# Four attention layers on one core: the wide layers' probabilities are transposed in 32x32 blocks by VectorE and put in place by transfers

## The edit

In wide steps PE no longer transposes. VectorE's `turn` transposes the divided probabilities in 32x32 blocks within SBUF, one slot after the scores; SyncE stores that tile (256 KB) to a scratch tensor in device memory and, after the next slot's store, loads it back with the blocks carried to other partitions (pieces of 512 bytes). `weigh` waits for that load and reads `pt` with a stride. The ring of raw probabilities falls from four to two in wide steps, the other two buffers hold the turned blocks, and `pt` has four buffers where `probsT` had two. Narrow steps keep the PE transposes. SyncE's list is unrolled by slots to put its other loads between these transfers, and small one-time tensors move into `pt`, `o_h` and a common tile to make room.

```diff
-        probsT = sb("probsT", [P, 2, 4, T])
+        pt = sb("pt", [P, 4, 4 * T])
...
+        blocks = [probs[:, 2 + r, :, :].rearrange("p h t -> p (h t)") for r in range(2)]
+        scratch = nc.dram_tensor("scratch", [4, P, 4 * T], F32)
...
+            def blocks_store(s, u):
+
+                sp.wait_ge(turned, 8 * s + u + 1)
+                wait(sp, pt_loaded[u % 4], 16 * (2 * s + u // 4))
+                sp.dma_start(scratch[u % 4], blocks[u % 2]).then_inc(blocks_out[u % 2], 16)
+
+            def pt_load(t, s, u):
+
+                sp.wait_ge(blocks_out[u % 2], 16 * (4 * s + u // 2 + 1))
+                if t == LAST_AT and u < 4:
+                    sp.wait_ge(o_ready, 4 * NARROW_AT if u < 2 else 4 * LAST_AT)
+                else:
+                    wait(sp, o_ready, 4 * t + u // 2 - 1)
+                sp.dma_start(pt[:, u % 4, :].rearrange("p (i r) -> p i r", i=4),
+                             scratch[u % 4].rearrange("(i l) (j r) -> (l j) i r", i=4, j=4))\
+                  .then_inc(pt_loaded[u % 4], 16)
...
+            def step(t, s, g, layer, prv):
...
+                for u in range(SLOTS):
+                    blocks_store(s, u)
+                    if u:
+                        pt_load(t, s, u - 1)
+                    elif prv == "wide":
+                        pt_load(t - 1, s - 1, 7)
+                    if u == 3 and t < 4 * G - 1:
+                        load_cv(0 if last else g + 1, 0, (v_ready, 4 * s + 3))
+                    if u == 5 and t < 4 * G - 1:
+                        load_cv(0 if last else g + 1, 1, (v_ready, 4 * s + 4))
...
-            def weigh(k, jj, kind, e, v_count):
-
-                wait(pe, pt_copied, 2 * k + 2)
+            def weigh(k, jj, kind, e, v_count, s):
+
+                if kind == "wide":
+                    for b in range(GB):
+                        u = 2 * jj + b
+                        pe.wait_ge(pt_loaded[u % 4], 16 * (2 * s + u // 4 + 1))
+                else:
+                    wait(pe, pt_copied, 2 * k + 2 - 8 * NARROW_AT)
...
-                                           v_sb[:, b, at:at + HD], probsT[:, b, h, :], start=True, stop=True)
+                                           v_sb[:, b, at:at + HD],
+                                           pt[:, (2 * jj + b) % 4, :].rearrange("p (i g q) -> p g i q", i=4, g=4)[:, h],
+                                           start=True, stop=True)
...
-                    if not (prv is None and u < TLAG):
+                    if (cur if u >= TLAG else prv) == "narrow":
                         transposes(n - TLAG, (u - TLAG) % 8)
...
+                ring = u % 2 if kind == "wide" else u % 4
                 scale = -1.0 if kind == "wide" else 1.0
                 for h in range(4):
-                    last = act.activation(probs[:, u % 4, h, :], ps_s[u % 2][:, h * T:(h + 1) * T], ACT.Exp,
+                    last = act.activation(probs[:, ring, h, :], ps_s[u % 2][:, h * T:(h + 1) * T], ACT.Exp,
...
+            def turn(n, s, u, prv):
+
+                wait(dve, norm_done, n + 1)
+                wait(dve, blocks_out[u % 2], 16 * (4 * s + u // 2))
+                if prv == "narrow" and u < 2:
+                    dve.wait_ge(pt_ready, 8 * (LAST_AT - NARROW_AT) - 1 + u)
+                dve.transpose(blocks[u % 2].rearrange("p (j h q) -> p j h q", j=4, h=4),
+                              probs[:, u % 2, :, :].rearrange("p h (l j) -> p j h l", j=4)).then_inc(turned, 1)
...
+                    if u and cur == "wide":
+                        turn(n - 1, s, u - 1, prv)
+                    elif not u and prv == "wide":
+                        turn(n - 1, s - 1, 7, None)
...
-                    if not (prv is None and u < TLAG):
+                    if (cur if u >= TLAG else prv) == "narrow":
                         pt_copy(n - TLAG, (u - TLAG) % 8, 4 * t + (u - TLAG) // 2)
```

More of the change, by code:

```diff
@@ L76, in build_program @@
         ones = sb("ones", [P, P])
[L78 to L82, removed]
         bias = sb("bias", [P, WIDE, T])
-        bo_sb = sb("bo_sb", [P, WIDE])
-        nw_sb = sb("nw_sb", [P, 1])
-        eps_sb = sb("eps_sb", [P, 1])
+        small = sb("small", [P, 16 + B])
+        bo_sb, nw_sb, eps_sb = small[:, 0:WIDE], small[:, 4:5], small[:, 5:6]
+        gate, low_rows, inv, root = small[:, 6:7], small[:, 8:10], small[:, 10:10 + GB], small[:, 16:16 + B]
         nw_h, nw_l = sb("nw_h", [P, 8, P], F32R), sb("nw_l", [P, 8, P], F32R)
@@ L93, in build_program @@
         result_sb = sq
[L94 to L99, removed]
+        once = pt[0:ROWS, 2:4, :].rearrange("p r n -> p (r n)")
+        once_r = o_h[0:ROWS].rearrange("p e a t -> p (e a t)")
+        alpha = once_r[:, 0:T]
+        sel = once_r[:, T:4 * T].rearrange("p (l t) -> p l t", l=WIDE)
+        iota_i = once[:, 4 * T:5 * T].bitcast(mybir.dt.int32)
+        iota_f = once[:, 5 * T:6 * T]
+        rows_sb = once[:, 6 * T:7 * T + 4]
+        tok_i = once[:, 7 * T + 8:7 * T + 12].bitcast(mybir.dt.int32)
+        tok_f = once[:, 7 * T + 16:7 * T + 24].rearrange("p (k c) -> p k c", k=2)
+        blocks = [probs[:, 2 + r, :, :].rearrange("p h t -> p (h t)") for r in range(2)]
+        scratch = nc.dram_tensor("scratch", [4, P, 4 * T], F32)
         x_raw = sq[:, :]
@@ L138, in build_program @@
         pt_copied = sem("pt_copied")
+        turned = sem("turned")
+        blocks_out = [sem("blocks_out0"), sem("blocks_out1")]
+        pt_loaded = [sem(f"pt_loaded{r}") for r in range(4)]
         o_ready = sem("o_ready")
@@ L236, in raw @@
             if layer == 0 and c == 2:
-                return probsT[:, :, :, :].rearrange("p r h t -> p (r h t)")[:, 0:CHUNK]
+                return pt[:, :, :].rearrange("p r n -> p (r n)")[:, 0:CHUNK]
             turn = (c + (c > 2)) % 2 if layer == 0 else c % 2
@@ new lines, in next_chunk, with next_wo @@
+            def next_chunk(layer, c, s):
+                sp.wait_ge(q_ready, 4 * s + c + 1)
+                sp.wait_ge(k_ready, 4 * s + c + 1)
+                load_chunk(layer + 1, c)
+            def next_wo(layer, part, s):
+                sp.wait_ge(y_ready, 4 * s + part + 1)
+                load_wo(layer + 1, part)
+            def step(t, s, g, layer, prv):
+                before_last = t in (G - 2, NARROW_AT - 2)
+                last = t in (G - 1, NARROW_AT - 1)
+                after_first = t in (0, G, LAST_AT)
+                for u in range(SLOTS):
[8 more added lines that the diff above has]
+                        load_cv(0 if last else g + 1, 1, (v_ready, 4 * s + 4))
+                    if before_last and u == 4:
+                        next_chunk(layer, 0, s + 1)
+                    if before_last and u == 6:
+                        next_chunk(layer, 1, s + 1)
+                    if last and u in (0, 2):
+                        next_chunk(layer, 2 + u // 2, s)
+                    if last and u == 3:
+                        load_chunk(layer + 1, 4)
+                    if last and u == 5 and layer == 0:
+                        load_chunk(layer + 1, 5)
+                    if last and u == 6:
+                        next_wo(layer, 0, s)
+                    if t == G and u == 0:
+                        next_wo(0, 1, s - 1)
+                    if after_first and u in (2, 4):
+                        if t == G:
+                            sp.wait_ge(y_ready, 4 * (s - 1) + u // 2 + 2)
+                        load_wo(layer, 1 + u // 2)
+                    if layer == 2 and u == 6 and g >= 2:
+                        store(g - 2)
@@ L372, in _ @@
             load_chunk(0, 5)
[L373 to L392, removed]
             def store(g):
@@ L397, in store @@
                              result_sb[:, step_cols(g)].rearrange("p (b c) -> p b c", b=GB)).then_inc(stored, 16)
-            for b in range(GB):
-                load_cv(1, b, (v_ready, 8 * G + 3 + b))
-            with sp.Fori(2, G) as g:
-                for b in range(GB):
-                    load_cv(g, b, (v_ready, 4 * g + (8 * G - 1 + b)))
-                store(g - 2)
+            for s in range(2 * G):
+                step(s, s, s % G, s // G, "wide" if s else None)
+            pt_load(NARROW_AT - 1, 2 * G - 1, 7)
+            next_wo(1, 1, 2 * G - 1)
+            for g in range(1, G + 1):
+                for b in range(GB):
+                    load_cv(g % G, b, (nv_ready, g))
+            load_chunk(2, 5)
+            for g in range(G):
+                step(LAST_AT + g, 2 * G + g, g, 2, "wide" if g else "narrow")
+            pt_load(4 * G - 1, 3 * G - 1, 7)
             for g in range(G - 2, G):
@@ L432, in _, with norm @@
                 clear(k[0:64, :, 1, :])
-            def norm(n, ring):
+            def norm(n, u, ring):
                 wait(pool, rden_ready, n + 1)
-                p = probs[:, ring, :, :]
-                pool.tensor_tensor(p, p, rden[:, ring, :].unsqueeze(2).to_broadcast([P, 4, T]), ALU.mult)\
+                p = probs[:, u % ring, :, :]
```

(63 more changed lines are left out.)

## What the kernel has to compute

```python
q = hidden_states @ Wq                 # 16 heads of 64
k = encoder_hidden_states @ Wk
v = encoder_hidden_states @ Wv
...
logits = jnp.einsum('bhqd,bhkd->bhqk', q, k) * scale
logits = logits + col_bias[None, None, :, :]
probs = jax.nn.softmax(logits, axis=-1)
out = jnp.einsum('bhqk,bhkd->bhqd', probs, v)
out = out.transpose(0, 2, 1, 3).reshape(B, HW, HEADS * HEAD_DIM)
out = out @ Wo + bo
out = out + residual
```

## Baseline

| | before |
|---|---|
| median of 3 runs | 943.74 us (941.83 to 944.35) |
| the profiled execution: its time, its span | 943.5 us, 941.7 us |
| busy over the span: PE, PEld | 888.0 us (94%), 804.3 us (85%) |
| busy over the span: DVE, ACT, POOL | 783.5 us (83%), 696.5 us (74%), 286.4 us (30%) |
| chain that ended last | PE 57%, DVE 28%, issue 9%, ACT 5% |
| transfers | 32.06 MB, mean 34 GB/s |

### One profiled run, no edit

How to read it: one execution, slowest core, us unless ns; L and a number is a source line. 1 busy time by engine, 2 the same in 40 slices (tenths; PEclk the granted TensorE clock), 3 DMA queues, 4 the chain that set the end, 5 groups by cost and what they waited for, 6 DMA issues and landing times.

```text
span 941.7 us, 25482 instructions
## 1 busy us (share of the span) xinstructions
PE 888.0 (94%) x7617; PEld 804.3 (85%) x7617; DVE 783.5 (83%) x2926; ACT 696.5 (74%) x2683; POOL 286.4 (30%) x284
## 2 busy tenths in 40 slices
PE   5899999999999999999999878877899999999996
PEld 5799999999999999999999766666699999999995
DVE  6898888888899888888887888888888888888885
ACT  5787777777788777777777787787887777777773
POOL 3132222222222222222222444443532222222221
PEclk9999999999999999999999999999999999999999
DMA  8110000000231000000011100010100110000000
GB/s 259 63 30 24 22 11 11 22 22 14 62 91 41 13 12 22 22 11 11 22 56 62 53 24 23 24 45 23 46 24 13 29 30 11 17 28 28 11 17 13
DMA packets 52111, 32.06 MB, mean 34 GB/s; under 512 B 3568, under 2 KB 50256, under 8 KB 52048
## 3 DMA queue, kind: packets, MB, share of 16 engines
q1 hardware_dynamic: 51824, 31.21, 11.2%
q10 hardware_dynamic: 224, 0.05, 0.0%
HBM read 13.42 MB, written 1.05 MB: 15 GB/s over the span
## 4 chain that ended last, share of the span: by engine, by line
PE 57%; DVE 28%; issue 9%; ACT 5%; DMA 0%; DVEq 0%; ACTq 0%
PE ps_t L607 9%; PE ps_o L621 7%; DVE probsT L1154 5%; DVE ps_s L1138 5%; ACT probs L889 5%; DVE k_l L1094 5%; PE ps_k L487 3%; PE ps_k L486 3%; PE ps_k L488 3%; PE ps_s L488 3%; PE ps_s L487 3%; PE ps_s L486 3%; PE ps_v L486 3%; PE ps_v L487 3%; PE ps_v L488 3%
## 5 line engine op out<-in xcount | busy, mean ns | idle before, releaser
L889 ACT ACTIVATE probs<-ps_s,nmax 128x128 f32<-128x128 f32 x1024 | 362.4, 368 | 216.1 <-DVE nmax L1138 185.6
L438 POOL TENSOR_TENSOR probs<-probs,rden 128x512 f32<-128x512 f32 x256 | 266.2, 1040 | 641.0 <-DVE rden L1149 641.0
L1138 DVE CUSTOM_DVE_ANT_0 ps_s<-ps_s,bias 128x128 f32<-128x128 f32 x768 | 199.9, 322 | 83.6 <-issue 80.8
L889 ACT ACTIVATION_READ_ACCUMULATOR probs<-ps_s,nmax 128x1 f32 x1024 | 210.9, 206 | 0.0
L1154 DVE COPY probsT<-ps_t 128x512 f32<-128x512 f32 x256 | 174.8, 683 | 17.7 <-PE ps_t L607 15.7
L607 PE MATMUL ps_t<-ident,probs 128*128 128x128 f32 x1024 | 166.4, 286 | 6.3 <-DVE probsT L1154 5.7
L607 PEld LDWEIGHTS ps_t<-ident,probs 128*128 128x128 f32 x1024 | 115.6, 144 | 37.6 <-issue 24.7
L1094 DVE TENSOR_TENSOR k_l<-ps_k,k_h 64x512 fp32r<-64x512 f32 x192 | 131.3, 684 | 1.3
L486 PE MATMUL ps_k<-c_l,w_h 128*128 (+1 forms) x384 | 116.7, 304 | 4.4 <-ACT w_h L813 2.5
L844 ACT ACTIVATE k_h<-ps_k 64x512 fp32r<-64x512 f32 x192 | 113.8, 593 | 6.7 <-PE ps_k L488 5.5
L486 PE MATMUL ps_s<-k_l,q_h 128*128 128x256 f32 x384 | 109.5, 285 | 2.7 <-DVE c_l L1041 2.7
(11 more groups left out here) (148 smaller groups left out, 1941.6 us busy)
## 6 DMA issues: line engine op xcount, KB each, us to landing
cv_h<-c_h SPq DMA_DIRECT2D x64, 128.0 KB, 2.2
cv_l<-c_l SPq DMA_DIRECT2D x64, 128.0 KB, 2.2
w_raw<-in_wv SPq DMA_DIRECT2D x6, 512.0 KB, 4.0
w_raw<-in_wk SPq DMA_DIRECT2D x11, 256.0 KB, 2.7
wo_raw<-in_wo SPq DMA_DIRECT2D x12, 128.0 KB, 2.1
w_raw<-in_wq SPq DMA_DIRECT2D x11, 128.0 KB, 2.9
v_sb<-in_ctx_in SPq DMA_DIRECT2D x2, 512.0 KB, 5.6
sq<-in_x SPq DMA_DIRECT2D x4, 256.0 KB, 6.5
```

What stands on the lines that cost most here:

```text
L438: pool.tensor_tensor(p, p, rden[:, ring, :].unsqueeze(2).to_broadcast([P, 4, T]), ALU.mult)\
L889: last = act.activation(probs[:, u % 4, h, :], ps_s[u % 2][:, h * T:(h + 1) * T], ACT.Exp, scale=scale, bias=nmax[:, u % 4, h:h + 1], accu ...
L1138: last = dve.tensor_tensor_reduce(sc, sc, bias[:, layer, :], 1.0, FAR, ALU.add, ALU.min, nmax[:, u % 4, h:h + 1])
```

## Measured

Run time went up by 0.88%.

The changed kernel takes 951.74 us (median; 950.17 to 953.14, 4 runs) against 943.77 us: ratio 1.0088, 95% interval 1.0075 to 1.0100. It is 8 us slower. Its profiled execution spans 951.3 us.

A forecast was written before the change was run, and what follows sets the result against it. The prediction took TensorE as the limit in wide layers, with VectorE becoming as tight. From 943.77 us, 96 pairs x 0.6 = 58 us less and about 5 us more at the end gave 891 us, range 865 to 930.

The forecast's parts named there:

- a block transpose of the same 512 columns, which I take at 0.6 to 0.8 us: On VectorE in wide layers: each 683 ns copy from PSUM becomes a block transpose of 0.6 to 0.8 us.
- VectorE's share of a pair: VectorE's work per head pair in wide layers: 99.91/120 x 7.74 = 6.4 us, said not to get lighter.
- a transpose of 1.4 us: On VectorE: a block transpose this long would by itself eat nearly the whole gain; slower had chance 0.15 overall.
- the same gain: Over all 96 pairs of the 24 wide steps: 0.6 us less per pair, 58 us in all.
- 7.1 us per pair: Wide layers: expected time of a head pair after the change, in place of 7.74 us before.
- 6.7 us of work per pair: TensorE in wide layers: what is left per pair without its transposes; at most 99 us could go.
- a loop that runs from one block's transpose over its load and its weighing back to a transpose: Wide layers: about 10.5 us plus the load, for two pairs, so 7.0 us per pair.
- the 1.03 that the transposes were priced at: TensorE in wide layers: two groups of four transposes per pair, 0.59 and 0.44 us, which the change takes off.
- the named danger: Transfers in wide layers: a 6 us load would make a pair 8.2 us, the kernel about 990; slower overall 0.15.
- 3.5 were forecast: A 256 KB load in wide layers: 3.5 us with 512-byte pieces and the store ahead, against 2.7 us before.
- the open end of the last step: End of the wide work: the last block's store and load lie open, about 5 us more.

## Looking back

### Why the prediction was wrong

The prediction was 891 us (865 to 930), faster; measured were 951.74 us, 8 us slower than before. In what follows a step is eight slots of four heads each, or four pairs of slots; of the 24 steps of the wide layers, 17 are much alike, the steady ones, and the other 7 lie at or next to the start or the end of a layer.

**Main cause of the outcome.** VectorE's block transpose reads its source with a stride of four float32 elements, 16 bytes, and takes 1116 ns for 512 columns; without the stride it takes 711. It replaced a copy of 683 ns on an engine that was already busy for 25.65 of 30.94 us of a steady step. Eight longer operations make 8 x (1.12 - 0.68) = 3.5 us per step; VectorE's busy time rose by 3.3 to 28.96, and it became the limit of a step that now takes 30.38 us. Of the 2.8 us of work that TensorE gave up in that step, 2.2 turned into its idle time. With the stride alone moved to ScalarE's read of the scores, the transfers, waits and operations otherwise the same, the kernel took 904.81 us, 47 us less than the changed kernel and 4.15% less than the kernel before.

**The step that failed** is the term "a block transpose of the same 512 columns, which I take at 0.6 to 0.8 us". That price holds for a dense source (710 ns) and not for this one (1116 ns). The prediction had named the stride nowhere, although it stands in the diff. Added to VectorE's share of a pair, which the prediction put at 6.4 us, two such operations make 7.3 us in place of 6.4; measured were 7.24 us of work per pair in a steady step. The remark that a transpose of 1.4 us would by itself eat nearly the whole gain set the mark too high: by the prediction's own rows 1.4 us gives VectorE 7.9 us per pair, more than the 7.74 of before, and at 1.12 us the gain was more than gone.

**What the prediction left out** is the steps that are not steady. It gave all 96 pairs of the 24 wide steps the same gain. With the long transpose, the 17 steady steps together gained 11.1 us, but the 7 others lost 16.8 and the setup and narrow steps 3.9: at a change of layer VectorE also splits weights into high and low parts, 4.1 us of work in the last step of the first layer, which used to fit into its idle time and now lengthens the step (30.77 to 33.69 us). Even with the stride moved away the 7 steps lost 2.4 us in all while the 17 steady ones gained 43.0. That is why 904.81 us and not 891 is what the change is worth without the stride; what keeps those 7 steps from gaining then was not tried. Nor was the cause of the 3.9 us in setup and narrow steps, 2.92 of which lie in the first narrow step. On the way into the narrow layer TensorE's granted clock stood at 0.50, the lower of its two levels (1.2 GHz), for 17 us on end in the changed kernel, after TensorE had been busy for only 4.4 of 6.7 us at the upper one; the kernel before has nothing longer there than 3.2 us. What that cost is open.

**What was right, and what was luck.** TensorE did bound the kernel before, and without its transposes a steady step can fall by the forecast amount: 7.1 us per pair were forecast, and with the stride moved the steady steps took mostly 28.2 to 28.8 us, 7.05 to 7.2 per pair, a gain of 43.0 / 68 = 0.63 us per pair against the forecast 0.6. That this size came out is luck. The prediction gave TensorE 6.7 us of work per pair and took its 7.1 from a loop that runs from one block's transpose over its load and its weighing back to a transpose. With the stride moved TensorE's work was 27.79 us in a steady step, 6.95 per pair, as it fell by 0.79 us per pair and not by the 1.03 that the transposes were priced at; and the loop did not bind: with a plain copy in place of the transpose, leaving out all stores and loads brought a steady step only from 28.04 to 27.90 us.

**The transfers** were the named danger and were not the cause. A load landed in 2.9 us (3.5 were forecast). With stores and loads left out, the changed kernel still took 946.67 us; with a plain copy in place of the transpose, leaving them out brought 903.03 down to 898.29. They cost about 5 us in all. The forecast had put 5 us on the open end of the last step alone; with the copy, that step went from 39.14 to 37.59 us when they were left out.

### What to carry to other kernels

When work leaves the engine that is the limit, add up the receiving engine in each kind of step, the steps with extra work (weight splits, changes of layer) apart from the steady ones: its idle time there is all that the move may cost. Cost a moved operation with the access pattern that the diff writes, not by its element count; here reading every fourth column was paid for in 192 transposes. A stride can be handed to another operation that reads the same data: here ScalarE took it at 367 ns instead of 366.

### What the runs showed of the hardware

- The block transpose of 128x512 float32 in SBUF took 710 ns from a dense source, 711 ns with a stride of 8 bytes within its 32-column runs, and 1116 ns with a stride of 16 bytes. The Trainium skill's "Advanced Engine Details and Errata", section "Memory Cachelines", says that SBUF has 16-byte lines and that accesses want at least two hits on a line to run at full rate. The three transposes agree with it: with elements of 4 bytes a dense run hits such a line four times, a stride of 8 bytes twice and one of 16 bytes once.
- A plain VectorE copy with the very same strided source took 647 ns, 469 ns less than the transpose. No run has this copy with a dense source, so whether the stride costs the copy anything is not shown.
- ScalarE's exponentials of 128x128 took 367 ns when they read PSUM with a stride of 16 bytes, and 366 ns without it (wide steps between 120 and 240 us).
